# The difference tile moves from the score tiles to the ring of the maxima, and its reduction comes a duo later

**Profiler page.** The page is one execution under the profiler, slowest core; times in us unless marked ns, Lnnn a source line. Parts: engine busy times, 40 slices in busy tenths (PEclk is TensorE's granted clock), DMA queues, the critical chain, the costliest instruction groups (busy, mean ns, idle before and its releaser), DMA issues.

```text
span 3071.4 us, 60964 instructions
## 1 busy us (share of the span) xinstructions
PE 2891.7 (94%) x17860; PEld 1171.8 (38%) x17860; DVE 2417.3 (79%) x4558; ACT 2458.6 (80%) x2857; POOL 993.3 (32%) x1007
## 2 busy tenths in 40 slices
PE   5999999999999999999999999999999999999985
PEld 3443333343333433333343333334333333434321
DVE  4878888888888887888888788888878888888830
ACT  1158888888888888888888888888888888888785
POOL 5232414334241433323134332323433233343001
PEclk7579999999999999999999999999999999999998
DMA  7001121121111212112121111212111111211111
GB/s 122 24 32 52 44 65 51 61 64 49 44 57 59 56 60 60 32 58 64 54 58 63 54 38 58 62 54 62 63 50 39 61 57 59 60 59 37 40 51 36
DMA packets 73941, 166.63 MB, mean 54 GB/s; under 512 B 27491, under 2 KB 28518, under 8 KB 71622
## 3 DMA queue, kind: packets, MB, share of 16 engines
q1 hardware_dynamic: 73670, 163.00, 18.3%
HBM read 36.71 MB, written 17.83 MB: 18 GB/s over the span
## 4 chain that ended last, share of the span: by engine, by line
PE 47%; issue 22%; ACT 21%; DVE 6%; POOL 2%; ACTq 1%; DMA 1%; DVEq 0%; SPq 0%; POOLq 0%
PE value_ps L515 16%; PE ring L537 13%; ACT probs L659 12%; PE score_ps L501 11%; ACT excess L678 8%; DVE mx L774 5%; PE score_ps L579 2%; PE score_ps L564 1%; PE score_ps L556 1%; PE score_ps L581 1%; PE score_ps L566 1%; PE score_ps L568 1%; DVE stats L799 1%; POOL fin L881 1%; PE ring L545 1%
## 5 line engine op out<-in xcount | busy, mean ns | idle before, releaser
L774 DVE TENSOR_REDUCE mx<-ring 128x1 f32<-128x512 f32 x3136 | 2017.1, 684 | 431.6 <-PE ring L537 273.0
L659 ACT ACTIVATE probs<-score_ps 128x1024 f32<-128x1024 f32 x2048 | 1997.3, 1022 | 260.0 <-PE score_ps L501 250.6
L537 PE MATMUL ring<-kstack,qstack 48*128 48x512 f32 x3616 | 1120.1, 457 | 20.4 <-DVE mx L774 8.7
L515 PE MATMUL value_ps<-probs,vones 128*32 128x512 f32 x8192 | 1094.2, 606 | 1.2 <-ACT probs L659 0.8
L501 PE MATMUL score_ps<-qstack,kstack 51*128 51x512 f32 x4096 | 871.4, 447 | 90.6 <-ACT excess L678 61.8
L537 PEld LDWEIGHTS ring<-kstack,qstack 48*128 48x128 f32 x3616 | 509.8, 189 | 937.1 <-DVE mx L774 835.7
L501 PEld LDWEIGHTS score_ps<-qstack,kstack 51*128 51x128 f32 x4096 | 395.6, 185 | 464.4 <-ACT probs L659 222.3
L881 POOL TENSOR_TENSOR dense<-dense,affine 128x512 f32<-128x512 f32 x128 | 164.0, 1281 | 921.8 <-ACT dense L712 920.5
L770 DVE CUSTOM_DVE_ANT_0 excess<-ring,excess 128x512 f32<-128x512 f32 x480 | 331.7, 691 | 90.5 <-ACT excess L678 78.0
L678 ACT ACTIVATE excess<-score_ps 128x512 f32<-128x512 f32 x480 | 286.9, 598 | 136.5 <-PE score_ps L537 78.2
L515 PEld LDWEIGHTS value_ps<-probs,vones 128*32 128x32 f32 x8192 | 161.5, 108 | 341.1 <-issue 299.8
(11 more groups left out here) (75 smaller groups left out, 1337.8 us busy)
## 6 DMA issues: line engine op xcount, KB each, us to landing
qstack<-parts SPq DMA_DIRECT2D x768, 64.0 KB, 2.5
fin<-taken SPq DMA_DIRECT2D x256, 128.0 KB, 2.9
xin<-x SPq DMA_DIRECT2D x16, 1024.0 KB, 7.8
base_cur<-base_new SPq DMA_DIRECT2D x16, 1024.0 KB, 5.4
fin<-recip SPq DMA_DIRECT2D x32, 512.0 KB
out<-fin SPq DMA_DIRECT2D x32, 512.0 KB, 2.6
qstack<-proj SPq DMA_DIRECT2D x64, 48.0 KB
kstack<-base_cur SPq DMA_DIRECT2D x8, 256.0 KB, 12.1
```

The lines of the kernel that those rows point to most:

```text
L515: mm = pe.matmul(value_ps[h4 * 32:(h4 + 1) * 32, :], vones[:, 2 * tp + c, hh * HALF + side * PAIRS + 2 * g + j, :, :], probs[:, q % 2 * GR ...
L537: pe.matmul(ps, qstack[nh][rows, pair, st * P:(st + 1) * P], keys, start=True, stop=True).then_inc(s_mm, 1)
L659: nc.scalar.activation(probs[:, q % 2 * GROUP + u % GROUP, :], score_ps[src][:, :], ACT.Exp, scale=EXP_SCALE).then_inc(s_probs, 1)
L774: nc.vector.tensor_reduce(most, src[:, :], AX.X, ALU.max).then_inc(s_mx, 1)
```

**Old kernel.**

- time, median of 3: 3078.78 us
- the profiled execution's own time: 3073.21 us
- its span: 3071.4 us
- TensorE (PE) busy: 2891.7 us, 94%
- ScalarE (ACT) busy: 2458.6 us, 80%
- VectorE (DVE) busy: 2417.3 us, 79%
- GpSimd (POOL) busy: 993.3 us, 32%
- L659, exponentials: 2048, 1022 ns each
- L774, reductions of maxima: 3136, 684 ns each
- L770, joined reductions: 480, 691 ns each, and a read of 0.08 us behind each
- L678, relu of the differences: 480, 598 ns each
- chain that ended last: PE 47%, issue 22%, ACT 21%, DVE 6%

**Task.**

```python
xn = _layernorm(x)
q = relu(xn @ Wq.T + Wq_b);  k = relu(keys @ Wk.T + Wk_b);  v = relu(values @ Wv.T + Wv_b)
score = einsum('bhsd,bhtd->bhst', heads(q), heads(k)) / sqrt(16)
a = einsum('bhst,bhtd->bhsd', softmax(score), heads(v))      # softmax takes each row's maximum
out = x + (transposed(a) + xn) + clip((xn @ sign(Wf).T) * scale + bias, -100, 100)
```

**Change tried.** The difference is written into a bank of the ring, like any tile of maxima, and no longer takes a turn of the score tiles. The order of the tiles within eight, the octet, is a table now: which pair of heads, which side, which half of the keys. The difference stays third of eight; the tile that it is joined with moves from the fourth place to the seventh, a duo later. Around the weighing one tile stands before and three behind in even duos, two and two in odd ones, as before. All 16 octets of a half step have a difference now, where one had none. Some waits change their order.

```diff
-        NOT_ASSISTED = (2,)
-        def assisted(n):
-            e = n % TILES // 4
-            return e % 2 == 0 and e not in NOT_ASSISTED
+        OCTET = [(1, 0, 0), (1, 1, 0), (0, 0, "difference"), (0, 1, 0), (1, 0, 1), (0, 1, 1), (0, 0, 1), (1, 1, 1)]
+        STANDS = [(1, 3), (2, 2)]
         def is_difference(n):
-            return assisted(n) and n % 4 == 2
+            return OCTET[n % 8][2] == "difference"
+        def joins_difference(n):
+            return OCTET[n % 8] == (0, 0, 1)
+        def maxima_of(d):
+            before, behind = STANDS[d % 2]
+            n = LEAD + d // 2 * 8 + d % 2 * sum(STANDS[0])
+            return range(n, n + before), range(n + before, n + before + behind)
...
-                for what in ("first", "job", "second", "difference"):
-                    there = {"job": some and d in JOB_DUOS[hh], "difference": is_difference(LEAD + 4 * d + 2)}
-                    if there.get(what, True):
+                for what in ("first", "job", "second"):
+                    if what != "job" or (some and d in JOB_DUOS[hh]):
                         at[what] = tile % 2
                         tile += 1
-                for k in range(4):
-                    if not is_difference(LEAD + 4 * d + k):
-                        at[k] = bank % RING
-                        bank += 1
+                for n in itertools.chain(*maxima_of(d)):
+                    at[n] = bank % RING
+                    bank += 1
...
-            e, k = n // 4, n % 4
-            g, st, pair = e // GROUP_DUOS, e % GROUP_DUOS // 2, e // GROUP_DUOS * 2 + e % 2
-            if assisted(n):
-                side, th = (1 - g, k) if k < 2 else (g, 1)
-            else:
-                side, th = k % SIDES, k // SIDES
-            return b, hh, side, pair, st, th
+            g, st = divmod(n // 8, NST)
+            i, other, th = OCTET[n % 8]
+            return b, hh, g ^ other, 2 * g + i, st, th
...
                 if is_difference(n):
-                    ps = tile(b, at["difference"], s_relu, 2 * DIFFS, hh * DIFFS + differences(n))[:, 0:BANK]
+                    ps = bank(b, at[n], s_relu, 2 * DIFFS, hh * DIFFS + differences(n))
                     keys = kdiff[rows, nh, :]
                 else:
-                    ps = bank(b, at[n % 4], s_mx, 2 * REDS, hh * REDS + reductions(n))[:, :]
+                    ps = bank(b, at[n], s_mx, 2 * REDS, hh * REDS + reductions(n))
...
-                act.wait_ge(s_mm, b * 2 * TILES + hh * TILES + n + 1)
                 wait(act, s_mx, b * 2 * REDS + hh * REDS + made)
-                nc.scalar.activation(excess[:, :], score_ps[src][:, 0:BANK], ACT.Relu).then_inc(s_relu, 1)
+                act.wait_ge(s_mm, b * 2 * TILES + hh * TILES + n + 1)
+                nc.scalar.activation(excess[:, :], ring[at[n]][:, :], ACT.Relu).then_inc(s_relu, 1)
...
-                if assisted(n) and n % 4 == 3:
+                if joins_difference(n):
```

More of the change, by code:

```diff
@@ L14 @@
+import itertools
 from contextlib import ExitStack
@@ L244, in attention_block @@
         assert (TILES - LEAD) // 4 + 1 < ROWS_DUO
-        NOT_ASSISTED = (2,)
-        GROUP_DUOS = DUOS // 2
-        def assisted(n):
-            e = n % TILES // 4
-            return e % 2 == 0 and e not in NOT_ASSISTED
+        OCTET = [(1, 0, 0), (1, 1, 0), (0, 0, "difference"), (0, 1, 0), (1, 0, 1), (0, 1, 1), (0, 0, 1), (1, 1, 1)]
+        STANDS = [(1, 3), (2, 2)]
+        assert TILES // 8 * 8 == TILES and LEAD % 8 == 0 and sum(map(sum, STANDS)) == len(OCTET)
         def is_difference(n):
-            return assisted(n) and n % 4 == 2
+            return OCTET[n % 8][2] == "difference"
+        def joins_difference(n):
+            return OCTET[n % 8] == (0, 0, 1)
         def differences(n):
             return sum(is_difference(k) for k in range(n + 1))
+        def maxima_of(d):
+            before, behind = STANDS[d % 2]
+            n = LEAD + d // 2 * 8 + d % 2 * sum(STANDS[0])
+            return range(n, n + before), range(n + before, n + before + behind)
         def reductions(n):
@@ L268, in plan @@
         def plan(hh, some, rows_duo):
-            duos, tile, bank = [], hh * (UNITS + DIFFS + len(JOBS[0])), 0
+            duos, tile, bank = [], hh * (UNITS + len(JOBS[0])), 0
             for d in range(DUOS):
                 at = {}
-                for what in ("first", "job", "second", "difference"):
-                    there = {"job": some and d in JOB_DUOS[hh], "difference": is_difference(LEAD + 4 * d + 2)}
-                    if there.get(what, True):
+                for what in ("first", "job", "second"):
+                    if what != "job" or (some and d in JOB_DUOS[hh]):
                         at[what] = tile % 2
                         tile += 1
-                for k in range(4):
-                    if not is_difference(LEAD + 4 * d + k):
-                        at[k] = bank % RING
-                        bank += 1
+                for n in itertools.chain(*maxima_of(d)):
+                    at[n] = bank % RING
+                    bank += 1
                 if d == rows_duo:
@@ L287, in plan @@
             return duos
-        FIRST_BANK = -reductions(LEAD - 1) % RING
         def duo_job(hh, some, d):
-            if some and d in JOB_DUOS[hh]:
-                return JOBS[hh][JOB_DUOS[hh].index(d)], JOB_DUOS[hh].index(d)
-            return None, None
+            return JOBS[hh][JOB_DUOS[hh].index(d)] if some and d in JOB_DUOS[hh] else None
         def place(b, hh, n):
@@ L531, in maxima @@
                 if is_difference(n):
-                    ps = tile(b, at["difference"], s_relu, 2 * DIFFS, hh * DIFFS + differences(n))[:, 0:BANK]
+                    ps = bank(b, at[n], s_relu, 2 * DIFFS, hh * DIFFS + differences(n))
                     keys = kdiff[rows, nh, :]
                 else:
-                    ps = bank(b, at[n % 4], s_mx, 2 * REDS, hh * REDS + reductions(n))[:, :]
+                    ps = bank(b, at[n], s_mx, 2 * REDS, hh * REDS + reductions(n))
                     keys = kstack[rows, nh * PAIRS + pair, th * BANK:(th + 1) * BANK]
-                pe.matmul(ps, qstack[nh][rows, pair, st * P:(st + 1) * P], keys,
+                pe.matmul(ps[:, :], qstack[nh][rows, pair, st * P:(st + 1) * P], keys,
                           start=True, stop=True).then_inc(s_mm, 1)
             def turn_maxima(b, hh, to):
+                pe.wait_ge(s_ms, b * 2 + hh + 1)
                 ps = bank(b, to, s_mrow, 2, hh + 1)
-                pe.wait_ge(s_ms, b * 2 + hh + 1)
                 rows = ps[0:MROWS * HALF, :].bitcast(BF16)
@@ L551, in do_job @@
                 if kind == "turn":
+                    pe.wait_ge(s_xn, nb * NA + k + 1)
                     ps = tile(b, to, s_xTc, NA, k + 1, hh)
-                    pe.wait_ge(s_xn, nb * NA + k + 1)
                     for ic in range(IC):
@@ L559, in do_job @@
                 elif kind == "project":
+                    pe.wait_ge(s_xs, nb * NA + k + 1)
                     ps = tile(b, to, s_qr, 4, oc * 2 + k + 1, hh)
-                    pe.wait_ge(s_xs, nb * NA + k + 1)
                     cols = slice(oc * P, (oc + 1) * P)
@@ L571, in do_job @@
                 else:
+                    pe.wait_ge(s_xs, nb * NA + k // 2 + 1)
                     ps = tile(b, to, s_dense, 4, k + 1, hh)
-                    pe.wait_ge(s_xs, nb * NA + k // 2 + 1)
                     for j in range(2):
@@ L614, in _ @@
             pe.wait_ge(s_kd, 3 * SIDES * len(KTERMS) * 16)
[L615 to L618, removed]
+            for n in range(TILES, TILES + LEAD):
+                maxima(-1, 1, n, {n: n % TILES % RING})
             def half_step(b, hh, now, att, last, prep, ahead):
@@ L627, in half_step @@
                 for d, at in enumerate(plan(hh, some, ROWS_DUO)):
-                    job, n = duo_job(hh, some, d)
+                    job = duo_job(hh, some, d)
+                    before, behind = maxima_of(d)
                     if att:
@@ L634, in half_step @@
                         scores(b, hh, att, 2 * d + 1, at["second"])
-                    n = LEAD + 4 * d
-                    ahead_of_values = 1 if assisted(n) else 2
                     if now:
-                        for k in range(ahead_of_values):
-                            maxima(b, hh, n + k, at)
+                        for n in before:
+                            maxima(b, hh, n, at)
                     if last if d < 2 else att:
@@ L642, in half_step @@
                     if now:
-                        for k in range(ahead_of_values, 4):
-                            maxima(b, hh, n + k, at)
+                        for n in behind:
+                            maxima(b, hh, n, at)
                         if d == ROWS_DUO:
@@ L666, in take, with take_difference @@
                 nc.scalar.activation(taken[:, a % 2, :], value_ps[:, :], ACT.Copy).then_inc(s_taken, 1)
-            def take_difference(b, hh, n, src):
```

(29 more changed lines are left out.)

**Predicted.** A loop through the relu, second scores, weighing and next exponentials, not one engine, was taken as the bound. 355 stages times 0.3 us is 107 us, less some 7 us for ring stalls: 3079 less 100 is 2979 us, range 2925 to 3062.

**Outcome.** Faster: a run takes 1.4% less time than it did.

The changed kernel takes 3033.28 us (median of four runs, 3030.86 to 3035.32); the kernel before took 3078.36 us beside it. The ratio is 0.9858, with a 95% interval from 0.9841 to 0.9875. It is faster, as forecast, but by 45 us where 99 us were forecast.

The account below looks back on a forecast made before the run.

Parts of the forecast that it names:

- The loop that set the time before: Relu holds a score tile, the odd duo's second scores wait, then weighing, next scores, exponentials and relu: 5.09 us a stage.
- The size of what was saved in a plain stage: Second scores directly following the first take about 0.3 us out of the loop: 0.16 us matmul idle and a late weight load.
- The sum's term for what is added: Ring of three turning through eight banks instead of seven: TensorE can stop on held banks, some 7 us off the gain.
- its way to a slower kernel: Fourth tile waits for the second's reduction; stages reach 5.15 us, some 500 stages give about 3105 us; chance of slower 0.12.
- The floor near 4.8 us: VectorE's six reductions and the joined one, about 4.7 us, with the ring's refilling stop a stage's gain near 4.8 us.
- The joined reduction, three tiles later, no longer waits for the relu: On VectorE: moving the joined reduction three tiles later removes its wait for the relu; no size given.
- The number of stages: 355 stages, the count of score weight loads waiting for the relu, times 0.3 us is 107 us.
- one more difference per half step is nearly neutral: The one difference added in each half step costs or gains almost nothing; no size given.

**Why the direction was right and the gain half as large.**

**The main cause of the outcome: the difference left the score tiles, so that TensorE no longer waits for ScalarE's relu in the middle of a stage, and that made the kernel 45 us faster (3078.36 to 3033.28 us). The gain is half of the forecast because the joined reduction went to the seventh of the eight places: there it starts late at the head of a long row of VectorE's, and with the joined reduction in the eighth place instead the kernel took 2984.09 us. That is 49 of the 54 us that are missing.** A stage here is what repeats, two duos with eight tiles of maxima; a plain one, without a job (a projection or a part of the dense layer, which takes a score tile besides), went from 5.13 us to 5.01 us in the mean, where a gain of 0.3 us was forecast.

**The loop that set the time before: right.** The prediction said that the relu held a score tile, that the odd duo's second scores waited for it, and that a weighing, the next scores, four exponentials and the relu closed a loop of 5.09 us. The chain of the kernel before held ScalarE with 21%; after the change it holds 3%. With the difference in the ring, a relu that starts 0.08 us later costs nothing: the changed kernel with only ScalarE's two waits in their old order took 3032.61 us, as the changed kernel did. In the kernel before, the same 0.08 us were worth 32 us: with these two waits exchanged and nothing else it took 3045.02 us against 3076.56 us. That is the plainest proof that the relu was in the path before and is not now.

**The size of what was saved in a plain stage: about right, but counted gross.** Forecast were 0.3 us a stage. From the second tile of maxima to the fifth TensorE went from 1.64 us to 1.30 us in the mean, 0.34 us less.

**The sum's term for what is added was the step that failed.** The prediction took 7 us off for stalls on the ring in the whole run, and gave the later place of the joined reduction no price but a wait less. Two costs stand against that:

- The joined reduction, moved to the seventh place, is the first behind the odd weighing. It started 0.77 us behind its matmul, a plain one about 0.53 us. The reductions behind it come late; the fourth tile of the next stage finds its bank held and starts 0.59 or 0.47 us behind the difference instead of 0.34 us; where it is 0.59 us, the odd scores and exponentials follow late, and the next scores wait for ScalarE, 0.12 us in that stage. Three runs show this cost. With the joined reduction in the eighth place and a plain one in the seventh, the kernel took 49 us less. With the joined reduction left in place and the one behind it cut to half its columns, which leaves half the keys of that tile out of the maximum, it took 2978.38 us, 55 us less. With only the order of VectorE's two waits ahead of the joined reduction exchanged, so that it started 0.69 us behind its matmul, it took 3007.81 us, 25 us less. The first of these got 19 us in the 291 plain stages and 29 us in the 156 that carry a job; in the changed kernel those with a job gained nothing (6.52 to 6.53 us).
- The fifth tile needs the bank of the second, since eight tiles now turn through three banks. The second tile's reduction starts some 0.53 us behind its matmul and takes 0.69 us, so that the fifth tile starts 1.27 to 1.29 us behind the second in all the stages shown. TensorE stops there, and behind the stop the weighing starts 0.50 us after the fifth tile and not 0.34 us. That is 0.16 us of the 0.34 us; over 291 plain stages it would be some 47 us, an estimate, since no run took this stop away. The prediction named nearly this wait (it said the fourth tile) as its way to a slower kernel, at 5.15 us a stage; it is real, but leaves the stage at about 4.91 us, the median of the plain stages with the joined reduction in the fourth or the eighth place, or with the shortened one.

**The floor near 4.8 us was not that of the busy engines.** The prediction added up reductions of 0.66 and 0.77 us to 4.7 us for VectorE. But one reduction starts before the one ahead of it has ended. Early in the kernel before, with maxima alone, VectorE did a stage's seven reductions in 4.20 us, one every 0.60 us (78.46 to 82.66):

```profile
78.46 0.68 DVE L770 CUSTOM_DVE_ANT_0 excess<-ring,excess 128x512 f32<-128x512 f32 x1
79.07 0.08 DVE L770 DVE_READ_ACCUMULATOR2_ANT mx<- 128x1 f32 x1
79.07 3.67 DVE L774 TENSOR_REDUCE mx<-ring 128x1 f32<-128x512 f32 x6
82.66 0.68 DVE L770 CUSTOM_DVE_ANT_0 excess<-ring,excess 128x512 f32<-128x512 f32 x1
```

What stopped the stage at 4.9 us is the turn of a bank: in the kernel with the shortened reduction VectorE idled 0.26 us ahead of the second tile's reduction, and the fifth tile still waited for it. In those early stages (the granted clock was 0.50, at 1.2 GHz) the changed kernel took longer than the one before, 4.58 instead of 4.20 us a stage, while the kernel with the later join alone took 4.20 us: that is the ring's price where no relu holds the stage.

**The joined reduction, three tiles later, no longer waits for the relu: true and worthless.** With the difference in the ring and the join in its old place the kernel took 3023.12 us, 10 us less than with it moved. The wait for the relu, 0.28 us there, did not make the stage longer than 4.91 us in the median. The late place took away a wait that cost nothing there and put a late start on the path.

**What the prediction passed over: the order of the waits.** The front of the document said that some waits change their order, and the prediction gave it no price. For ScalarE's two waits that was right by luck in the changed kernel; in the kernel before it is 32 us. The timeline showed it: ScalarE's relu came 0.65 us behind the start of its matmul.

**The number of stages was wrong, and luck covers it.** The prediction multiplied by 355, the weight loads that waited for the relu. Times a gain of 0.12 us that is 43 us, nearly the measured 45 us, but the time does not lie there: in the two traces 31.0 us come from 291 plain stages, 3.9 us from the 64 around the octet that had no difference before, and 9.5 us from the end of the run, nearly all without differences, where the kernel before still gave them a turn of the score tiles; the 156 stages with a job lost 1.7 us. The prediction did not price the end, and some 6.7 us lie in three stages of the last batch, in which the granted clock was lower in the kernel before only (0.72 against 1.00). That one more difference per half step is nearly neutral was right. In the way to the other side, 500 stages of 0.06 us more make 3109 us and not 3105 us.

With the joined reduction in the eighth place the time is within 5 us of the forecast 2979 us, but the plain stage is at 4.91 us and not at 4.8 us: the forecast would have been met by gains in the stages with a job (27 us) and at the end (9 us). Why the kernel with the join in its old place is 39 us slower than that one stays open in part: 17 us lie in stages with a job and 19 us in plain ones, and the cause in them is not shown.

**What to carry to other kernels.**

When a buffer moves from one pool to another, price the pool that receives it: count the time from a write to the freeing of its bank and compare it with the time in which the producer comes round to that bank again. Look at which instruction heads the row behind a long uninterruptible block, since a late start there delays all behind it; put the plain one there and the one with extra waits later. Where an instruction waits for two things, wait first for the one that has long been done and last for the one that comes last; but only on the path does it pay. Count the stages by kind before multiplying a gain by their number: here 291 of 511 were plain, and a gain in those said nothing of the rest.

**What the runs showed of the hardware.**

- A wait that stands between the wait for the last event and the instruction cost 0.08 us here. ScalarE's relu started 0.65 us behind the start of its matmul with that matmul's wait first and another wait behind it, and 0.56 to 0.57 us with the order exchanged. VectorE's joined reduction went from 0.77 us to 0.69 us in the same way. The Trainium skill, "Perfetto Trace Analysis", section "Identifying Dependency Chains", says that an instruction that waits on several engines may have separate wait instructions put in front of it. The traces agree: the chain of the kernel before has a piece of ScalarE's queue for the line of the first wait (L676), of 0.04 us.
- The joined reduction still starts 0.69 us behind its matmul and a plain one about 0.53 us. What these 0.16 us are, the increment of a semaphore that stands in between or the operation itself, was not told apart.
- Behind TensorE's stop for a bank the next step came later as well: two tiles of maxima right behind other matmuls take 0.40 us to the end, and 0.58 us after the stop, with the weighing 0.51 instead of 0.33 us behind them. The rows suggest the weight load as the reason: without the stop it started 0.23 us ahead of the fifth tile's matmul (1484.77 and 1485.00 in the kernel before), with it both start together (1480.27). No run tested this.
- Reductions of 128x512 took 0.69 us each and started 0.60 us apart when nothing held them (seven in 4.20 us), so that their durations can't be added up to a floor.
- The same gap at the same place in every stage was a matter of banks. The Trainium skill, "Perfetto Trace Analysis", section "Optimization Strategy", says that a gap that repeats on the engine that should be saturated can mean too few buffers in SBUF or PSUM. The 1.27 to 1.29 us between second and fifth tile agree with it. No run tried a longer ring: the kernel's two score tiles of two banks, the weighing's bank and the ring of three take eight banks.
